# Orders of their own for the last two attention iterations, fewer row fills ahead of the first routed block

## The diff under test

Iterations 6 and 7 (HEAVY = 6) get an order of their own, `light`, on DVE and POOL, and other engines follow. On DVE all rounds of the top-k run in one piece, with only the low part of the attention output between them; residual, positions, the low part of the next probabilities, norm statistics and the whole router come behind. On POOL six scatters stand ahead of `root2` in iterations 6 and 7, and nine of sequence 5 ahead of the last `root2`. On PE the ranks and the first transpose of normalised tokens (`transpose_x2`) move behind `attend`, and the ranks get PSUM places by sequence. ACT takes the high part of the probabilities at the end of an iteration, ahead of `ln2_apply`. Behind the attention, the logits of sequence 7 go ahead of the gate and up products of block 1, and the router of sequence 7 ahead of `hidden(1)`. SP issues 12 of the 16 padding DMAs, waits for these 12, loads the first two routed blocks, and issues the last 4 then.

```diff
@@ -45,6 +45,7 @@
 ROUTED = TOKENS * TOPK // P + EXPERTS
 INSIDE = 4
+HEAVY = INSIDE + 2
 FIRST = TILES - INSIDE * TPB
...
@@ -55,6 +56,7 @@
 UNROLL = 2
 OUT_BEHIND = 4
+EARLY_PADS = 12
 FILLS = BATCH - 1
...
@@ -281,8 +283,9 @@
         ps_lg = ps[:, 2, 0:TPB * EXPERTS].rearrange("p (t e) -> p t e", e=EXPERTS)
         ps_sht = tokens_in_bank[2][:, 0:HC, :]
-        ps_rank = ps[:, 2, HPAD:HPAD + TPB * EXPERTS].rearrange("p (t e) -> p t e", e=EXPERTS)
-        ps_tot = ps[:, 2, HPAD + TPB * EXPERTS:HPAD + (TPB + 1) * EXPERTS]
+        rank_at = [(2, HPAD)] * (HEAVY - 3) + [(7, HPAD)] * (BATCH - 2 - (HEAVY - 3)) + [(3, 0), (2, HPAD)]
+        ps_rank = [ps[:, bank, at:at + TPB * EXPERTS].rearrange("p (t e) -> p t e", e=EXPERTS) for bank, at in rank_at]
+        ps_tot = [ps[:, bank, at + TPB * EXPERTS:at + (TPB + 1) * EXPERTS] for bank, at in rank_at]
         ps_tab = ps[0:1, 2, 0:3 * ROUTED]
...
@@ -540,9 +543,14 @@
                 load_block(n, xn2_v, INSIDE * TPB + n, n % UNROLL)
             sp.wait_ge(pads_ready, 1)
-            for e in range(EXPERTS):
+            def pad(e):
                 row = sp.value_load(pad_tab[0:1, e:e + 1], min_val=e * REGION, max_val=e * REGION + TOKENS)
                 sp.dma_start(sorted_dram[bass.ds(row, P), :], zeros).then_inc(padded, 16)
+                return row
+
+            for e in range(EARLY_PADS):
+                pad(e)
+
             def row_of(n):
...
@@ -555,18 +563,22 @@
 
             sp.wait_ge(tables_ready, 1)
-            sp.wait_ge(padded, 16 * EXPERTS)
+            sp.wait_ge(padded, 16 * EARLY_PADS)
             sp.wait_ge(y_filled, 16 * 2 * FILLS)
...
                 for j in range(UNROLL):
                     load_sorted(g * UNROLL + j, j, first=True)
+            for e in range(EARLY_PADS, EXPERTS):
+                row = pad(e)
             sp.wait_ge(w_ready, 1 + READY)
...
             for m in range(1, UNROLL):
                 sp.dma_start(sorted_dram[bass.ds(row + m * P, P), :], zeros).then_inc(spare_padded, 16)
+
+            sp.wait_ge(padded, 16 * EXPERTS)
 
...
@@ -782,6 +794,8 @@
                 if isinstance(n, int) and n < 2:
                     pe.wait_ge(x1_ready, TILES)
+                    if n == 1:
+                        pe.wait_ge(rank_taken, BATCH - 1)
                 else:
...
@@ -796,16 +810,23 @@
                 reached(pe, sel_ready, b + 1)
                 reached(pe, rank_taken, b)
-                reached(pe, rexp_ready, b + 1)
-                if inside(b + 1):
-                    reached(pe, sht_lo_ready, 2 * (b + 1) + 1)
+                if b < HEAVY - 3:
+                    reached(pe, rexp_ready, b + 1)
+                    if inside(b + 1):
+                        reached(pe, sht_lo_ready, 2 * (b + 1) + 1)
+                elif b < BATCH - 2:
+                    reached(pe, shid_ready, 2 * INSIDE)
+                elif b == BATCH - 2:
+                    reached(pe, x1_ready, TILES)
                 else:
+                    reached(pe, rexp_ready, b + 1)
                     reached(pe, sy_added, 2 * INSIDE)
-                pe.matmul(ps_rank[:, 0, :], upper[:, :], sel[:, 0, :], start=True, stop=True)
-                pe.matmul(ps_rank[:, 1, :], upper[:, :], sel[:, 1, :], start=True, stop=False)
-                pe.matmul(ps_rank[:, 1, :], ones[:, :], sel[:, 0, :], start=False, stop=True)
+                rank, tot = ps_rank[b], ps_tot[b]
+                pe.matmul(rank[:, 0, :], upper[:, :], sel[:, 0, :], start=True, stop=True)
+                pe.matmul(rank[:, 1, :], upper[:, :], sel[:, 1, :], start=True, stop=False)
+                pe.matmul(rank[:, 1, :], ones[:, :], sel[:, 0, :], start=False, stop=True)
                 for t in range(TPB):
-                    mm = pe.matmul(ps_tot, ones[:, :], sel[:, t, :], start=t == 0, stop=t == TPB - 1)
+                    mm = pe.matmul(tot, ones[:, :], sel[:, t, :], start=t == 0, stop=t == TPB - 1)
                 mm.then_inc(rank_mm, 1)
...
@@ -840,14 +861,18 @@
 
             def iteration(i):
+                light = i >= HEAVY
                 if within(i - 1):
                     transpose_probs(i - 1)
-                if within(i - 2):
+                if within(i - 2) and not light:
                     transpose_x2(i - 2, 0)
...
                 if within(i - 1):
                     attend(i - 1)
+                if light:
+                    ranks(i - 3)
+                    transpose_x2(i - 2, 0)
                 if inside(i - 2):
...
@@ -862,7 +887,7 @@
                 if within(i + 2):
                     transpose_x(i + 2)
-                if within(i - 3):
+                if within(i - 3) and not light:
                     ranks(i - 3)
...
@@ -892,13 +917,13 @@
             hidden_transpose(0)
             transpose_x2(BATCH - 1, 1)
+            ranks(BATCH - 2)
             block_transpose(2, 0)
+            logits(BATCH - 1)
             gate_up(1, 1, 0)
-            ranks(BATCH - 2)
-            logits(BATCH - 1)
             down(0, 0, 0)
+            ranks(BATCH - 1)
             bridge(2)
-            ranks(BATCH - 1)
             bridge(3)
...
@@ -1043,14 +1068,17 @@
                 hi(high, src, next_hi)
 
+            def probs_hi(b):
+                reached(act, pt_mm, b + 1)
+                reached(act, o_mm, b)
+                hi(pt[0], ps_pt, pt_hi)
+
             def iteration(i):
-                if within(i - 1):
-                    reached(act, pt_mm, i)
-                    reached(act, o_mm, i - 1)
-                    hi(pt[0], ps_pt, pt_hi)
+                if within(i - 1) and i <= HEAVY:
+                    probs_hi(i - 1)
                 if inside(i - 2):
                     shared_tokens_hi(i - 2, 0)
-                if within(i - 2):
+                if within(i - 2) and i < HEAVY:
                     take_x2(i - 2, 0)
...
@@ -1059,6 +1087,8 @@
                     reached(act, y_mm, 2 * (i - 1))
                     hi(ot[0], ps_qo, o_hi)
+                if i >= HEAVY:
+                    take_x2(i - 2, 0)
                 if i == 1:
...
@@ -1081,6 +1111,8 @@
                 if i == -2:
                     hi_of_wo_and_coef()
+                if within(i) and i >= HEAVY:
+                    probs_hi(i)
                 if within(i - 1):
...
@@ -1134,8 +1166,8 @@
             take_x2(BATCH - 1, 1)
             tokens_hi(2, 2)
+            router_exp(BATCH - 1)
             gate_silu(1)
-            router_exp(BATCH - 1)
             for n in range(2, FIRST):
...
@@ -1298,17 +1330,17 @@
                 if part == 0:
                     dve.wait_ge(rank_mm, b + 1)
-                    if within(b + 1):
+                    if b < HEAVY - 3:
                         dve.wait_ge(lg_mm, b + 2)
                     kstep.order()
-                    kstep.did(dve.tensor_tensor(posn[:, :, :], ps_rank, posbase[:, :].unsqueeze(1).broadcast_to([P, TPB, EXPERTS]),
+                    kstep.did(dve.tensor_tensor(posn[:, :, :], ps_rank[b], posbase[:, :].unsqueeze(1).broadcast_to([P, TPB, EXPERTS]),
                                                 ALU.add))
...
                 elif part == 1:
                     kstep.order()
-                    dve.tensor_tensor(posbase[:, :], posbase[:, :], ps_tot, ALU.add).then_inc(rank_taken, 1)
+                    dve.tensor_tensor(posbase[:, :], posbase[:, :], ps_tot[b], ALU.add).then_inc(rank_taken, 1)
                     kstep.did(dve.tensor_tensor(posn[:, :, :], posn[:, :, :], sel[:, :, :], ALU.mult))
...
@@ -1378,7 +1410,7 @@
                 if within(i + 1):
                     queries_lo(i + 1, 1)
-                if within(i - 1):
+                if within(i - 1) and i < BATCH:
                     lo(pt[1], ps_pt, pt[0], pt_hi, i, pt_lo)
...
@@ -1397,6 +1429,8 @@
                     shared_hid(i - 2, 0)
                 if i == BATCH:
+                    for part in range(4):
+                        positions(i - 3, part)
                     tokens_lo(0, 0)
...
@@ -1420,7 +1454,7 @@
                 if within(i + 3) and i >= 0:
                     ln1_stats(i + 3)
-                if within(i - 3):
+                if within(i - 3) and (i < HEAVY or i > BATCH):
                     positions(i - 3, 0)
...
@@ -1458,6 +1492,36 @@
                     router_weights(i - 2, 2)
 
+
+            def router(b):
+                router_max(b)
+                for part in range(3):
+                    router_softmax(b, part)
+                for part in range(3):
+                    router_top(b, part)
+                for part in range(3):
+                    router_weights(b, part)
+
+            def light(i):
+                if i == HEAVY:
+                    queries_lo(i + 1, 1)
+                    lo(pt[1], ps_pt, pt[0], pt_hi, i, pt_lo)
+                    shared_add(i - 3, 1)
+                take_first(i)
+                top_round(i, 1)
+                top_round(i, 2)
+                lo(ot[1], ps_qo, ot[0], o_hi, i, o_lo)
```

(43 more changed lines are left out.)

## The program it belongs to

```python
# attention, x: [8, 256, 512], K = V = ctx
Q = layernorm(x) @ Wq.T
s = coef * (Q @ K.T);  s = s - max(s)
s = where(s < top_k(s, 54)[-1], -inf, s)
x = x + softmax(s) @ V @ W_o.T
# mixture of experts, h: [2048, 512]
h = layernorm(x)
w, ids = top_k(softmax(h @ gate_w.T), 6);  w = w / sum(w)
out = x + sum over the 6 chosen e of w_e * swiglu_e(h) + swiglu_shared(h)
# swiglu(h) = (silu(h @ w1.T) * (h @ w3.T)) @ w2.T
```

## Where the time went without the edit

| what | value |
|---|---|
| time, median of 3 runs | 1179.93 us (1176.01 to 1181.35) |
| the profiled execution, its own time | 1180.43 us |
| its span in the profile | 1178.8 us |
| PE busy | 1111.6 us (94%) |
| DVE busy | 562.6 us (48%) |
| ACT busy | 320.8 us (27%) |
| POOL busy | 574.9 us (49%) |
| chain that ended last, by engine | PE 88%, DVE 4%, issue 3%, DMA 2%, SPq 2% |

### One profiled run, no edit

How to read it: one execution, slowest core, us unless ns; L and a number is a source line. 1 busy time by engine, 2 the same in 40 slices (tenths; PEclk the granted TensorE clock), 3 DMA queues, 4 the chain that set the end, 5 groups by cost and what they waited for, 6 DMA issues and landing times.

```text
span 1178.8 us, 24621 instructions
## 1 busy us (share of the span) xinstructions
PE 1111.6 (94%) x6782; PEld 1035.8 (88%) x6783; DVE 562.6 (48%) x1442; ACT 320.8 (27%) x597; POOL 574.9 (49%) x368
## 2 busy tenths in 40 slices
PE   5779999868969999999999999999999999999998
PEld 4679999757968999999999999999999999899997
DVE  4877888774635333343433334343333333333333
ACT  3444555423321222222222222222222212222221
POOL 3542456556722765442405315415489888674400
PEclk9999999968989999999999999999999999999999
DMA  8275479667771455244244244243397996997721
GB/s 304 89 267 212 147 249 401 246 247 282 289 275 59 159 190 185 81 155 155 76 160 146 82 154 145 91 146 102 134 254 201 211 232 162 200 184 160 173 89 45
DMA packets 91208, 210.36 MB, mean 178 GB/s; under 512 B 10416, under 2 KB 10416, under 8 KB 88608
## 3 DMA queue, kind: packets, MB, share of 16 engines
q0 software_dynamic: 27024, 83.57, 25.8%
q1 hardware_dynamic: 48880, 98.51, 24.6%
q10 hardware_dynamic: 15264, 27.79, 6.4%
HBM read 113.76 MB, written 96.08 MB: 178 GB/s over the span
## 4 chain that ended last, share of the span: by engine, by line
PE 88%; DVE 4%; issue 3%; DMA 2%; SPq 2%; ACT 1%; POOL 1%; DVEq 0%; ACTq 0%; POOLq 0%
PE ps L768 41%; PE ps L791 22%; PE ps L756 5%; PE ps L778 4%; PE ps L676 3%; PE ps L638 3%; PE ps L715 3%; PE ps L660 2%; PE ps L608 2%; PE ps L741 1%; SPq L544 1%; PE ps L699 1%; DVE tail L1170 1%; DVE slots L1170 1%; SPq L545 1%
## 5 line engine op out<-in xcount | busy, mean ns | idle before, releaser
L768 PE MATMUL ps<-slots,tail 128*128 (+1 forms) x3120 | 534.7, 327 | 0.0
L768 PEld LDWEIGHTS ps<-slots,tail 128*128 128x128 f32 x3120 | 500.6, 190 | 0.0
L791 PE MATMUL ps<-slots,tail 128*128 (+1 forms) x1170 | 288.4, 391 | 1.4 <-DVE tail L1170 1.4
L791 PEld LDWEIGHTS ps<-slots,tail 128*128 128x128 f32 x1170 | 215.6, 188 | 39.1 <-DVE tail L1170 1.7
L942 ACT ACTIVATE tail<-ps 128x512 fp32r<-128x512 f32 (+2 forms) x276 | 140.7, 558 | 294.4 <-PE ps L756 271.6
L1805 POOL CAST slots<-raw 128x4352 fp32r<-128x4352 f32 x16 | 62.9, 3932 | 311.3 <-PE ps L791 245.9
L1170 DVE TENSOR_TENSOR tail<-ps,tail 128x512 fp32r<-128x512 f32 (+2 forms) x276 | 165.5, 638 | 60.8 <-ACT tail L942 60.5
L1476 DVE SCALAR_TENSOR_TENSOR arena<-arena,weight,ps 128x352 f32<-128x352 f32 x106 | 61.5, 580 | 265.6 <-ACT arena L1032 265.6
L1850 POOL DMA_INDIRECT acc<-y_dram,rows_y x96 | 148.8, 1550 | 53.7 <-issue 30.2
L1032 ACT ACTIVATE arena<-ps 128x352 f32<-128x352 f32 x130 | 60.3, 464 | 413.4 <-PE ps L768 413.4
L1807 POOL TENSOR_TENSOR slots<-raw,slots 128x4352 fp32r<-128x4352 f32 x16 | 153.4, 9587 | 1.4
(11 more groups left out here) (169 smaller groups left out, 850.4 us busy)
## 6 DMA issues: line engine op xcount, KB each, us to landing
y_dram<-zeros SPq DMA_DIRECT2D x14, 2048.0 KB, 13.7
arena<-sorted_dram SPq DMA_DIRECT2D x106, 264.0 KB, 2.7
y_dram<-arena ACTq DMA_DIRECT2D x106, 256.0 KB, 2.0
raw<-w POOLq DMA_DIRECT2D x14, 1408.0 KB, 6.9
raw<-w POOLq DMA_DIRECT2D x28, 256.0 KB, 7.5
arena<-xn_dram SPq DMA_DIRECT2D x24, 256.0 KB, 3.5
sorted_dram<-zeros SPq DMA_DIRECT2D x17, 264.0 KB, 3.7
acc<-x SPq DMA_DIRECT2D x8, 512.0 KB, 8.7
```

Source lines behind the costliest of these rows:

```text
L768: mm = pe.matmul(bank, a[:, c, :], slots[:, bass.ds(off + at, INNER)], start=c == 0 and part == 0 and w == 0, stop=c == KC - 1 and part == 1)
L791: mm = pe.matmul(ps_y[j % 2], a[:, c, :], slots[:, bass.ds(off + at, D)], start=c == 0 and part == 0 and w == 0, stop=c == HC - 1 and part ...
```

## Measured

Change in run time: +0.85%.

The changed kernel takes 1190.63 us (median of 8 runs, 1183.84 to 1192.33), the kernel before 1180.04 us (1176.01 to 1181.35). The ratio is 1.0085, with a 95% interval of 1.0063 to 1.0108: slower by about 10 us. The forecast was 1181.5 us, in a range of 1171 to 1188 us.

A forecast was written before the change was run, and what follows sets the result against it. PE carries 88% of the chain but waits for others where the change acts. +8.3 us (attention) - 5.8 us (paddings) = +2.5 us, less about 1 us for the clock, gives 1181.5 us; range 1171 to 1188 us.

The forecast's parts named there:

- the last root: End of the attention on GpSimd: nine scatters (11.4 us) ahead of the last root2 put it at about 291 instead of 281.95 us.
- the term for TensorE's clock: Over the whole kernel: less about 1 us for a clock that falls less in the shorter wait.
- a later first hidden transpose: On PE behind the attention: the first hidden transpose moves from 288.79 to about 297 us, +8.3 us.
- the paddings: Before the first routed block: four of sixteen issues leave the path, saving 5.8 of 9.3 us; scatters end before the twelfth lands.
- the order around block 1: Behind the attention: moving the router ahead of block 1 changes next to nothing.
- the chain of scatters, root, exponential and router: In the late attention: sequence 4's router waits for ACT's exponential, behind ln2_apply, root2 and six scatters of 1.26 us (7.6 us).
- the top-k of sequence 7: On DVE, behind the whole router of sequence 4: estimated to start at 247 us instead of 240.84.
- the projection of sequence 6: On PE in the late attention: estimated at 252.5 us instead of 248.53.
- the projection of sequence 7: The last projection on PE, as sequence 5's router again goes first: estimated at 277 us instead of 273.29.
- The transposes of the probabilities of sequence 6: On PE: sequence 6's top-k ends some 7 us earlier, but these transposes, waiting for scores and logits, gain only 1.5 us.
- those of sequence 7: On PE in the late attention: the transposes of the last probabilities stay unchanged.
- The scatter's length: On GpSimd: 1.26 us for each scatter, so 7.6 us for six and 11.4 us for nine.

## Afterwards

### Why the prediction was wrong

The main cause of the 10.6 us is the pair of new orders in the last attention iterations: scatters ahead of `root2` on GpSimd, and the whole router ahead of the next top-k and attention output on VectorE. With both taken out of the changed kernel it took 1177.35 instead of 1190.63 us, 13.3 us less by the medians and 11 us by the ratios to the kernel before. The kernel before with nothing but the padding part took 1177.52 us. The rest of the new orders thus costs or brings nothing in sum that these runs can measure; in the traces it loses time around block 1 and wins it back at the first sorted rows.

How it works is one chain. Six scatters of 1.27 us stand between the positions and `root2`; behind `root2` wait `ln2_apply` and `router_exp` on ScalarE; for the exponential waits the router on VectorE; and behind the router stands all that feeds TensorE next. VectorE's wait for the exponential grew from 1.3 to 17.6 us. The scatters are the outer lock: with the root put ahead of them the kernel took 1185.7 us; with only the router moved out of the way it took 1193.3 us, since the later positions pushed nine scatters and the last root back to 302.8 us. With the root first, moving the router brought a further 8.4 us by the medians. The traces show only 2.3 us of that up to block 3 (93.0 against 95.3 us after the transposes of the probabilities of sequence 5, the reference point for all traces here); where the rest arises stays open.

The step that failed is the term for TensorE's clock. The forecast added 8.3 us for a later first hidden transpose, took 5.8 us off for the paddings, put the order around block 1 at nothing, and took 1 us off for a clock that would fall less. Up to block 3's transpose TensorE was idle for 7.3 us longer, and it needed 9.9 us more for nearly the same matmuls, at a granted clock of 0.76 instead of 0.81 up to the first hidden transpose and of 0.63 instead of 1.00 from there to block 3. So the clock cost 9.9 us where a gain of 1 us was forecast, and that nearly makes up the miss.

Point by point:

- The prediction named the chain of scatters, root, exponential and router, and the runs confirm it. It put the first hidden transpose 8.3 us later; it came 15.5 us later, of which 2.8 us had arisen ahead of the reordered part, so 12.7 us belong to what came behind it. Of these, 7.4 us are idle time of TensorE and 5.3 us slower matmuls.
- From the same reference point, the other steps fared alike: the top-k of sequence 7 was forecast 6 us later and came 8.3 us later, the projection of sequence 6 4 and 6.4 us, the projection of sequence 7 3.7 and 8.5 us. The transposes of the probabilities of sequence 6 were to come 1.5 us earlier and came 0.3 us later, those of sequence 7 were to stay and came 3.5 us later.
- The same work took longer: the projection of sequence 5 8.44 us against 5.74 us, behind a wait of 3.3 us instead of 2.5; that of sequence 6 8.54 against 7.33 us; that of sequence 7 7.22 against 5.74 us. These three alone are 5.4 us. The first of them held VectorE's residual, and behind it the positions of sequence 3 and the scatters, for 1.4 us. But how long it takes is not a matter of the new order alone: in the kernel with nothing but the padding part, behind the same wait of 2.5 us as before, it took 7.10 us.

```profile
227.26 8.44 PE L688 MATMUL ps<-slots,tail 128*128 128x512 f32 x24 [3.31 <-DVE tail L1202]
```

- From the first hidden transpose to that of block 3 TensorE took 14.0 us against 9.6 us, with no wait in it: the difference is matmuls at the low one of the two clock levels, 1.2 GHz, for a part of their time, behind a wait of 3.1 us (gate and up of block 1 took 6.44 us, against 4.09 us before). The Trainium skill's page "TensorE: Matmul & The Clock Gate" says in its part on the HAM clock gate that the array's clock is throttled unless it has been busy recently. The trace agrees as far as it goes.
- "Moving the router ahead of block 1 changes next to nothing" held for the time and not for the stretch. With that order put back the stretch took 10.8 us instead of 14.0 us and the time stayed at 1190.6 us, for the wait for the first sorted rows grew from 2.3 to 4.8 us.
- The scatter's length was right, and its place in the sum too: the last root was forecast for about 291 us and came at 298.0 us, right behind the ninth scatter. That the engine is held at all by a DMA that it only issues shows in 0.96 us of busy time for each. The Trainium skill's page "DMA: Bandwidth & Descriptors", section "SWDGE vs HWDGE vs iDMA", says that a GpSimd core computes the descriptors in software. The busy time fits that; the rows do not show what the engine does in it.
- The padding was forecast to save 5.8 us of the 9.3 us. In the changed kernel the wait fell by 7.0 us, to 2.3 us: twelve issues took 16.0 us where sixteen had taken 23.0 us, and the last padding still set the load. But the reason given, that scatters end before the twelfth padding lands, is false for the old order: with the padding part alone the wait fell only to 6.5 us and the time by 2.8 us, to 1177.5 us, since the last scatter set the load. What lets the scatters end in time is the order around block 1, and not the nine scatters ahead of the last root. With the root put first and that order kept, the wait was 2.5 us, and 2.2 us with the router moved too; with the nine scatters kept and that order put back it was 4.8 us. So in these traces the scatters ahead of the root bought nothing.

The sum in the traces: 17.2 us lost up to block 3 (block 3's transpose 100.5 against 83.3 us after the reference point), 7.0 us won back at the first sorted rows, 10.2 us net, against 10.6 us in the medians. The split of the 17.2 us into 7.3 us of idle time and 9.9 us of slower matmuls is TensorE's own account; the two feed each other, since a slow matmul can delay the next wait. Nor do single traces decide microseconds, as runs of one kernel spread over 4 to 11 us.

### What to carry to other kernels

An instruction that is short but heads a chain through three other engines must not stand behind a queue of long, uncritical ones, however sure it is that the queue "has to be done anyway": ask for each engine's program which instruction another engine waits for, and put it first. Two orders can lock in series, so undoing one alone may show nothing (here 1193.3 us against 1190.6 us, intervals overlapping) while it is worth 8.4 us once the other is undone. Where new waits of TensorE are forecast, the slower matmuls behind them need a term of their own: here 9.9 us beside 7.3 us of idle time. And where a wait on the path has two releasers that end close together, shortening one is worth only the distance to the other: 2.8 us here instead of 5.8.

### What the runs showed of the hardware that was not expected

How long the first projection of the reordered part took, 24 matmuls, changed between traces by more than the wait ahead of it. Behind 2.5 us of wait it took 5.74 us in the kernel before and 7.10 us with the padding part alone, in the same order; behind 3.3 to 3.5 us it took from 7.35 us (the root first) to 8.44 us (the changed kernel). So one trace of each kernel does not give the price of a longer wait at one place. And in the kernel with the root first, the router moved and the order around block 1 put back, the load of block 2 took 11.2 us to land. It went out 2.3 us after SyncE had issued 1.4 MB of weights, and beside scatters; the median of the four such loads after it was 2.8 us. Which of the two slowed it is not shown.
